# Edge additions ahead of the sums, and source indices copied by VectorE, in a two-layer graph network

**Profile.** One profiled execution on the slowest core, in us unless ns is written; L12 is line 12 of the kernel. 1 busy time (PEld: TensorE's weight loads), 2 busy tenths in 40 slices (PEclk: granted clock), 3 DMA queues, 4 the chain that ended last, 5 costly groups with the idle time before them and its releaser, 6 DMA issues. The chain is left out here.

```text
span 8091.2 us, 135486 instructions
## 1 busy us (share of the span) xinstructions
PE 6726.5 (83%) x34168; PEld 5120.8 (63%) x34169; DVE 3777.1 (47%) x6763; ACT 4104.7 (51%) x8680; POOL 4639.0 (57%) x4912
## 2 busy tenths in 40 slices
PE   7888888888888888878888888888888888888888
PEld 5666666666666666666666666666666666666666
DVE  5444444444444444444445544554445454455545
ACT  5544555454554545545544545555555555555554
POOL 5555555555555555555553656566666666566665
PEclk9888988898998988888887989999898999999988
DMA  3222222222222222222221212222111222211221
GB/s 96 46 45 45 46 46 45 45 46 45 48 46 45 46 45 46 45 46 46 46 42 32 39 36 38 38 38 39 37 38 38 38 38 37 38 38 38 39 37 38
DMA packets 603764, 348.15 MB, mean 43 GB/s; under 512 B 293219, under 2 KB 561344, under 8 KB 603474
## 3 DMA queue, kind: packets, MB, share of 16 engines
q0 software_dynamic: 156000, 162.10, 11.9%
q1 hardware_dynamic: 119998, 105.46, 5.0%
q10 hardware_dynamic: 327732, 80.20, 4.9%
HBM read 338.84 MB, written 8.39 MB: 43 GB/s over the span
## 5 line engine op out<-in xcount | busy, mean ns | idle before, releaser
L822 PE MATMUL bank<-part_high,owner_hot 125*128 125x512 f32 (+1 forms) x9625 | 3982.9, 420 | 543.3 <-issue 315.5
L822 PE MATMUL bank<-part_low,owner_hot 125*128 125x512 f32 (+1 forms) x9625 | 3765.7, 405 | 254.7 <-issue 251.9
L803 POOL DMA_INDIRECT gathered<-projected_rows,index x2500 | 2366.8, 947 | 1823.6 <-issue 808.8
L803 POOL DMA_INDIRECT gathered<-hidden_rows,index x2375 | 2250.4, 948 | 1477.6 <-issue 642.7
L822 PEld LDWEIGHTS bank<-part_high,owner_hot 125*128 125x128 f32 x9625 | 2004.2, 208 | 1049.9 <-issue 567.7
L822 PEld LDWEIGHTS bank<-part_low,owner_hot 125*128 125x128 f32 x9625 | 2006.2, 208 | 654.7 <-issue 322.9
L915 ACT ACTIVATE owner_hot<-owner_in,minus_piece 125x256 fp32r<-125x256 f32 (+2 forms) x5250 | 2087.6, 479 | 284.9 <-issue 255.4
L1051 DVE SCALAR_TENSOR_TENSOR placed_rows<-window_f,places,bank 128x512 f32<-128x512 f32 x1375 | 1020.8, 742 | 1626.7 <-remote 1044.7
L851 PEld LDWEIGHTS bank<-onehot,message 128*97 128x97 f32 (+1 forms) x12500 | 1039.9, 144 | 767.8 <-issue 667.7
L851 PE MATMUL bank<-onehot,message 128*97 128x64 f32 (+1 forms) x12500 | 1198.7, 242 | 366.6 <-issue 256.8
L1093 DVE TENSOR_TENSOR sums<-sums,bank 97x64 f32 (+1 forms) x1250 | 266.0, 213 | 2502.0 <-remote 1964.2
(11 more groups left out here) (110 smaller groups left out, 890.5 us busy)
## 6 DMA issues: line engine op xcount, KB each, us to landing
edge_r<-in_edge ACTq DMA_DIRECT2D x620, 80.0 KB
owner_in<-owner_rows SPq DMA_DIRECT2D x375, 128.0 KB
gathered<-projected_rows,index POOLq DMA_INDIRECT x2500
gathered<-hidden_rows,index POOLq DMA_INDIRECT x2375
edge_r<-in_edge ACTq DMA_DIRECT2D x620, 40.0 KB
owner_in<-owner_rows SPq DMA_DIRECT2D x125, 192.0 KB
index<-in_src_cols ACTq DMA_DIRECT2D x1240, 2.5 KB
owner_in<-owner_rows SPq DMA_DIRECT2D x250, 64.0 KB
```

The source lines that it names most:

```text
L803: pool.indirect_dma_start(gathered_rows(k, row)[:, t, :], None, table, bass.IndirectOffsetOnAxis(ap=index[k][:, t:t + 1], axis=0)).then_in ...
L822: last = nc.tensor.matmul(bank[pick_home[n]][:, 0:(b.stop - b.start) * D], pick_hot(n, j), part[0:NP, b, :].rearrange("p b f -> p (b f)"), ...
```

**Timings so far.**

| what | value |
|---|---|
| runs | 8,057.3, 8,127.64, 8,100.83 us |
| median of the runs | 8,100.83 us |
| the profiled execution, its own time | 8,092.98 us |
| its span in the trace | 8,091.2 us |
| mean granted TensorE clock | 0.894 of full speed |
| TensorE busy | 83% of the span |
| GpSimd, ScalarE, VectorE busy | 57%, 51%, 47% |

**Computes.**

```python
h = relu(layernorm(x))
m = relu(concat(h[src], edge16) @ w1a + b1a) @ w1b + b1b      # one row per edge
agg = segment_sum(m, dst) / max(count, 1)
x = x + relu(concat(h, agg) @ w2a + b2a) @ w2b + b2b          # layer 0
h = relu(layernorm(x))
out = x + (1 + eps) * h + segment_sum(relu(h[src] + edge32), dst)   # layer 1
```

**Patch.**

1. On VectorE each chunk starts with `add_edges(k)`. Then comes a new copy: the 128x5 source numbers for the same slot of the next iteration, from a table `sources` to `index[k]`. After it `add_window(k-2)`, `mark(k)` and the selects, as before.
2. The table `sources` (128 x 625 x 5) is loaded once, in `prepare`, and stays in SBUF. The index DMAs that ScalarE issued in each chunk are gone, and `load_chunk` becomes `load_edges`. GpSimd waits for a new semaphore, `indexed`, in place of the DMA's.
3. Room for the table: `onehot` and `placed_rows` lie in `hidden` during layer 0 (so their rows below read `hidden`) and in one buffer in layer 1; the five messages become one buffer `messages`; `squares` and `masked` borrow space from `sums` and `messages`; ROW_PAD (the pitch of `bases`) goes from 8 to 5. ScalarE waits for two more semaphores before it clears `sums` in `prepare`.
4. The first indices of each layer are copied by VectorE (five copies) in place of five DMAs by SyncE.

```diff
-ROW_PAD = 8
+ROW_PAD = SLOTS
...
+        sources = sb("sources", [P, CHUNKS, TILES], I32)
...
-        def load_first_indices(sp, layer):
+        def copy_first_indices():
             for k in range(SLOTS):
-                sp.dma_start(index[k][:, :], src_cols[:, k, :]).then_inc(index_in[layer][k], 16)
+                nc.vector.tensor_copy(index[k][:, :], sources[:, k, :])
...
-                    load_first_indices(sp, 0)
+                    sp.dma_start(sources[:, :, :], src_cols).then_inc(sources_in, 16)
...
                     act.wait_ge(places_ready, 1)
+                    act.wait_ge(parts["split"], LN_STEPS)
+                    act.wait_ge(parts["high_copied"], LN_STEPS)
                     nc.scalar.copy(sums[:, 0:SCRATCH_EDGES], zero_col[:, 0:1].broadcast_to([P, SCRATCH_EDGES]))
...
                     def gathers(k, i, first=False):
-                        pool.wait_ge(index_in[layer][k], 16 * i + 16)
                         pool.wait_ge(rectified, SLOTS * i + (k + 1))
                         if not first:
+                            pool.wait_ge(indexed, SLOTS * i + (k + 1 - SLOTS))
                             pool.wait_ge(pieces_summed, NPICKS * i + (NPICKS + picks_ahead[k]))
...
-                    def load_chunk(k, i):
-
-
-                        act.dma_start(index[k][:, :],
-                                      src_cols[:, bass.ds(SLOTS * i + k, 1), :].rearrange("p o t -> p (o t)")
-                                      ).then_inc(index_in[layer][k], 16)
+                    def load_edges(k, i):
+
+
                         if layer == 0:
...
                     def chunks(i, first=False, last=False):
                         for k in range(SLOTS):
+                            add_edges(k, i)
+                            if not last:
+                                nc.vector.tensor_copy(
+                                    index[k][:, :],
+                                    sources[:, bass.ds(SLOTS * i + (k + SLOTS), 1), :].rearrange("p o t -> p (o t)")
+                                    ).then_inc(indexed, 1)
                             if not (first and k < 2):
                                 earlier, slot = at(i, k - 2)
                                 add_window(slot, earlier)
                             mark(k, i)
-                            add_edges(k, i)
```

More of the change, by code:

```diff
@@ L163, in gnn_kernel @@
         gathered = [sb(f"gathered{k}", [P, TILES, H1]) for k in range(SLOTS)]
-        message = [sb(f"message{k}", [P, TILES, SUMS]) for k in range(SLOTS)]
-        onehot = [sb(f"onehot{k}", [P, TILES, WINDOW]) for k in range(SLOTS)]
+        messages = sb("messages", [P, SLOTS * TILES, SUMS])
+        message = [messages[:, k * TILES:(k + 1) * TILES, :] for k in range(SLOTS)]
         owner_in = sb("owner_in", [P, PICK_ROWS, P])
-        placed_rows = [sb(f"placed_rows{s}", [P, PIECE, D]) for s in range(2)]
         wide_rows = [sb(f"wide_rows{s}", [P, P]) for s in range(WIDES)]
         bank = [ctx.enter_context(nc.psum_tensor(f"bank{k}", [P, PSUM_COLS], F32)) for k in range(8)]
-        index_in = [[sem(f"index_in{layer}_{k}") for k in range(SLOTS)] for layer in range(2)]
         gathers_in = [[sem(f"gather_in{layer}_{k}") for k in range(SLOTS)] for layer in range(2)]
@@ L213, in gnn_kernel @@
         assert SCRATCH <= SUM_COLS
-        sources = sums[:, 0:SCRATCH_EDGES].bitcast(I32).rearrange("p (i k t) -> p i k t", k=SLOTS, t=TILES)
+        sources_by_iter = sources[:, :, :].rearrange("p (i k) t -> p i k t", k=SLOTS)
         by_iter = sums[:, SCRATCH_EDGES:SCRATCH_ROWS].bitcast(I32).rearrange("p (s e) -> p s e", e=CHUNK)
@@ L655, in sum_near_windows @@
             added = sem(f"added{layer}")
+            indexed = sem(f"indexed{layer}")
             rectified = sem(f"rectified{layer}")
@@ L690, in sum_near_windows @@
             owner_hot = sb(f"owner_hot{layer}", [P, PIECES * NPICKS * P], F32R, scope=scope)
+            hot_cols, placed_cols = SLOTS * TILES * WINDOW, 2 * PIECE * D
+            if layer == 0:
+                flat = hidden[:, :, :].rearrange("p b f -> p (b f)")[:, 0:hot_cols + placed_cols]
+            else:
+                flat = sb("onehot_and_placed", [P, hot_cols + placed_cols], scope=scope)[:, :]
+            onehots = flat[:, 0:hot_cols].rearrange("p (k t w) -> p k t w", k=SLOTS, w=WINDOW)
+            onehot = [onehots[:, k, :, :] for k in range(SLOTS)]
+            placed_halves = flat[:, hot_cols:hot_cols + placed_cols].rearrange("p (s b f) -> p s b f", s=2, f=D)
+            placed_rows = [placed_halves[:, half, :, :] for half in range(2)]
             places_flat = places[:, :, :].rearrange("p i r -> p (i r)")
@@ L1263, in _ @@
                             last = nc.tensor.matmul(bank[3][0:width, 0:WINDOW], message[0][:, t, 0:width],
[L1264 removed]
+                                                    far_onehot[:, t, :], start=(t == 0), stop=(t == TILES - 1))
                         last.then_inc(window, 1)
@@ L1312, in update_nodes @@
             parts = split_semaphores(1)
-            masked = [sb(f"masked_late{s}", [P, LN_BLOCKS, D], scope=scope) for s in range(2)]
+            masked = [borrowed_steps(flat_messages, s) for s in range(2)]
             SPLIT_AFTER = 6
@@ L1493, in _ @@
                     sp.wait_ge(hidden_out, ROWS_MOVED * LATE_STEPS)
-                    for k in range(SLOTS):
-                        sp.wait_ge(index_in[1][k], 16)
                 @block.gpsimd
```

27 lines of the change are left out of this document (14 added, 13 removed).

**Outcome.** The kernel now needs 2.7% less time.

The changed kernel takes 7,873.11 us (median of four runs, 7,860.77 to 7,884.9) beside 8,097.64 for the kernel before (four runs on the same chip, 8,057.3 to 8,127.64): a ratio of 0.9726, 95% interval 0.968 to 0.9771. The forecast was 7,850 in 7,570 to 8,130. The profiled execution took 7,860.77 us, its span is 7,859.0, so 232.2 us less than the span of before.

The account below looks back on a forecast made before the run. TensorE, the busiest engine, was taken to be held by waits, "issue" stalls and its low clock. Terms -120 - 66 - 108 + 40 + 2 = -252 gave 7,850 us on the median, range 7,570 to 8,130.

Parts of the forecast that it names:

- Edges first: VectorE's chunks: edge addition no longer behind sums and one-hot, so it starts 0.64 us earlier after a late release.
- 1.15 us shorter: Chain from VectorE's release to ScalarE's owner one-hots: 0.64 us from the order plus 0.51 from the dropped DMA issue.
- Owner one-hots: TensorE's 98 waits for ScalarE's owner one-hots, 153.6 us: 100 us gained, total falling below 70.
- 98 x 1.15: TensorE's waits for owner one-hots times the chain's shortening: at most 113 us, of which 100 was taken.
- the first rival: TensorE's own stalls keep the time: gains at the one-hots are lost at the next stall; 8,060 us, chance 0.21.
- No index DMA on ScalarE: ScalarE's queue loses 1,240 issues: pick copy and owner one-hots come 0.51 us earlier; pick-copy waits gain 20 us.
- Less DMA traffic: 26% of packets go, easing TensorE's stalls: 70 us, 108 with the clock; stall bounds 0 and 217.
- the second rival: DMA traffic makes TensorE's releases late, so the full 26% of stalls goes: 7,470 to 7,700 us, chance 0.20.
- The clock: TensorE loses less to the low clock when less idle, 0.55 us per us: 66 us more; mean clock 0.90 to 0.92.
- What VectorE pays: 1,240 index copies, 213 us of VectorE; on TensorE's path 26 us, 40 with the clock; upper bound 168.
- The slower rival: Gathers become the wait in front of VectorE's chunk, 310 us over 250 iterations: 8,410 us, chance 0.12.
- What would show it: Signs: ScalarE's layer-1 edge wait under 300 us, owner one-hots under 70, no index waits, clock 0.90 to 0.92, VectorE about +200.

Follow-up runs that it names:

- the second set's chip: Chip of the second set of runs, four kernels beside the kernel before; there the kernel before took 7,855.87 us.
- the kernel nearest to the changed one, thin owner loads: Changed kernel with SyncE's later owner-number loads cut to one partition of 128: 7,788.71 us, ratio 0.9909 to the kernel before.
- the copies alone: Changed kernel with VectorE's old order (sums, one-hot, edge addition, index copy): 7,979.28 us, ratio 0.9874 to the kernel before; 8,014.2 us, 0.9892 in a later set.
- the third set: Kernel before, old order with copies, new order in layer 0 only, and changed kernel on one chip: 8,118.93, 8,014.2, 7,818.39 and 7,877.46 us.
- the order alone: Kernel before with only the edge addition moved first in VectorE's chunk, index DMAs still on ScalarE: 7,885.45 us, ratio 0.976.

**Why the prediction was right, point by point.**

The total was right (forecast -252, measured -225 by the medians) and so were the sign, the clock and VectorE's load. The composition was not: errors of the terms cancelled, so that the closeness of the total is partly luck. It is luck of the chip too: on the second set's chip the kernel nearest to the changed one gained 67 us.

- *Edges first.* The mechanism was right in that the edge addition left its place behind the late release, and wrong in where its chain then begins. The step that failed here is the chain "1.15 us shorter": I counted the instructions between VectorE's release and the edge addition (0.64) and the issue (0.51), as if the chain still began at that release. The addition needs only the edge product, which TensorE finishes and announces earlier, so the whole chain up to the pick copy left the release: it shrank from 2.41 to 0.11 us in the places shown. So the pick copies, given 20 us with a bound of 46, lost 112 in the first pair of profiles; and the waits that VectorE ends, given 0 because they "start from the late release itself", lost 104.1 + 71.9 - 20.9 - 6.8 = 148. Not all of this is the order's. With the copies alone, in the old order, pick copies stand at 9.8 and 12.2 us in two sets and placed rows at 7.4 and 10.0, so either edit ends these. The waits for the sums are the order's on the slower chip: in layer 0 of the third set they fell from 71.5 us with the copies alone to 7.0. That VectorE is sooner done after a release when the edge addition isn't behind it would explain that, but is argued; on the faster chip they did not fall (180.0 us in layer 0 with the new order, 165.3 with the old). Single waits scatter between profiles of one kernel (the pick copies stand at 50.9 us in the third set's profile of before), so these sizes hold to some 60 us.
- *Owner one-hots.* They were to give 100 us and gave 7. The waits in layer 0, before and after:

```profile
PE bank L822 <- ACT owner_hot L920: 132.5, 96, 2.5
```

```profile
PE bank L838 <- ACT owner_hot L936: 122.3, 122, 1.8
```

  The single wait did get shorter, by 0.8 of the forecast 1.15 us: by the single waits in the traces, their median in layer 0 fell from 1.70 to 0.88 us (in the third set 1.72 before, 1.49 with the copies alone, 0.72 with the new order in layer 0). What failed is the product 98 x 1.15, which holds the number of waits fixed: it rose from 96 to 122, about one in each of layer 0's 125 iterations. Why there are more is not shown; that TensorE, held less elsewhere, comes to this place sooner would do it, as the first rival has it. One of those that are left runs like this in the changed kernel's timeline:

```profile
1994.86 0.27 PE L848 MATMUL bank<-ident,wide_rows 128*128 128x128 f32 x1
...
1996.76 0.26 ACT L943 COPY edge_r<-bank 32x128 f32<-32x128 f32 x1 [2.29 <-remote]
...
1997.04 2.91 ACT L931 ACTIVATE owner_hot<-owner_in,minus_piece 125x256 fp32r<-125x256 f32 x7
...
1999.98 1.70 ACT L936 ACTIVATE owner_hot<-owner_hot 125x1792 fp32r<-125x1792 f32 x1
...
2001.81 0.49 PE L838 MATMUL bank<-part_high,owner_hot 125*128 125x512 f32 x1 [1.03 <-ACT owner_hot L936]
```

  The chain starts at TensorE's transpose, done at 1995.13 and told so that the copy starts at 1996.76; then come 4.6 us of ScalarE's own work. VectorE's late release isn't in this one. I took the chain of one timeline for all 98 waits.
- *No index DMA on ScalarE.* Behind the new order its issue costs 6 us, inside the noise. In the old order the index part as a whole gave 96 and 108 us in two sets, but that the issue is what gave them is not shown: with loads back on ScalarE the ratio is 0.988, much as without them on other chips. Nor do the runs price GpSimd's wait, which was put at nothing: with the copies alone GpSimd waits 463.4 us for the ReLU (52.4 before) in place of 507.4 for index DMAs. Two terms that shorten one chain can't be added.
- *Less DMA traffic.* 70 us, 108 with the clock, were charged to a term that measured nothing: with the packets back the ratio is 0.971. The bound of 217 us, and with it the second rival, is gone.
- *The clock.* Forecast 66 + 38 = 104 us from less idle time; TensorE's busy time for the same work fell by 95, 113 less in layer 0 and 19 more in layer 1. The clock followed the idle time, but by layer: 0.89 to 0.93 in layer 0, 0.91 to 0.90 in layer 1.
- *What VectorE pays.* The single line of the copies (duration ns min/median/max):

```profile
L1115 DVE COPY index<-sources x1240: 150/165/411, 87.4 to 7809.4; 128x5 int32 x176, 128x5 int32<-128x5 int32 x2
```

  165 ns against 172 from the cast of the earlier trace rows. What they cost on the path (26 us, 40 with the clock) no run separates. The longest took 411 ns, so no copy stood long behind a gather, which takes 0.95 us; 769 of them started while a gather ran, with a median of 166 ns against 165 for the others. The Trainium skill (SBUF — State Buffer, section "Who interferes with whom") describes the ports that VectorE and GpSimd share as an exclusive lock, in which the second comer waits. For VectorE the trace doesn't show this: neither the copies (whether they ran in a two-port mode no row tells) nor layer 1's edge additions with two inputs in SBUF (324 to 399 ns) waited out a gather. For GpSimd it does, in the timeline at the end of the first iteration as in the earlier trace rows, where the gather ends 0.84 us after the addition:

```profile
114.19 5.13 DVE L1052 TENSOR_TENSOR self_part<-self_part,bias_self 125x4800 f32<-125x4800 f32 x1
114.61 5.55 POOL L819 DMA_INDIRECT gathered<-projected_rows,index  x1 [0.30 <-issue]
```
- *The first rival* (TensorE's own stalls keep the time) held in part: the "issue" time grew by 161 us, while the waits that other engines end shrank by 268 (444.6 to 176.8, the four kinds of the earlier trace rows). In the third set it grew by 85 (859.9 to 944.8).
- *The slower rival* named gathers as the new wait. The line of the edge additions in layer 1 shows it, before and after (busy us, mean ns, idle before in us):

```profile
L1087 DVE TENSOR_TENSOR gathered<-gathered,edge_r 128x160 f32<-128x160 f32 x625 | 200.7, 321 | 0.0
```

```profile
L1100 DVE TENSOR_TENSOR gathered<-gathered,edge_r 128x160 f32<-128x160 f32 x625 | 204.4, 327 | 118.7 <-DMA gathered<-hidden_rows,index 38.3 <-issue 16.0 <-DVE gathered L1077 1.5
```

  118.7 us where there was none, 38.3 of it for gathers, far from 310; that this is what layer 1 loses isn't shown, as TensorE's added idle time has no semaphore.
- *What would show it.* Clock, index waits and VectorE's load came out as said, though the order alone ends the index waits too (13.9 us). The wait for owner one-hots was to fall below 70 us and stands at 146.4. ScalarE's wait for the edge addition in layer 1 was to fall below 300 us and stands at 909.9, nearly all of it there (1,154.4 in the earlier trace rows):

```profile
ACT messages L956 <- DVE gathered L1100: 909.9, 201, 11.0
ACT messages L956 <- issue: 681.7, 168, 8.6
```

  By the code, the addition of a chunk still stands behind the sums of the chunk before, on the same engine, and in layer 1 it also needs a pick that VectorE selects there. So a late release holds it one chunk later instead of at once. This is argued, not shown; that ScalarE's wait is no loss in itself was said ahead.

**What to carry to other kernels.**

An in-order engine that waits for a late signal should first do whatever needs only earlier signals. The price of the old order is not the instructions moved but the difference between the two signals; read both release times from the trace. And judge a reordering stage by stage: on one chip the same edit gave 205 us in one layer and cost 41 to 59 in the other, and the version with the edit in one layer was the fastest.

Two edits that shorten one chain overlap: here 202 and 108 us alone made some 225 together. One timeline shows a mechanism, not how often it occurs; before multiplying by a count of waits, look at a second and a third of them. And the count is not fixed: here the waits became half as long and more numerous.

**What the runs showed of the hardware.**

Chips differ by more than most changes bring: the kernel before took medians of 8,087 to 8,119 us in three sets of runs and 7,856 in another, within about 1% in each. On the faster chip the old and new orders of layer 0 lay closer (3,888.6 and 3,852.4 us, against 4,096.7 and 3,891.7), though the slower one of that pair had spare loads besides; the cost of the new order in layer 1 was there too. What the chips differ in the profiles do not tell.

180,000 small packets more or less, and 89 MB of owner loads, had no effect that these runs can tell on layer 0. TensorE's late releases and the stalls inside its matmul groups, up to 2.7 us each in the pieces and 3.9 in the scatter of the changed kernel's profile, stay unexplained. The stalls are there with and without this traffic (893.3 us with the spare loads on SyncE, 842.0 with the thin owner loads).
